# Ten direct tiles fetched row by row by SyncE in stage two of a relational graph convolution

## The chip, the cores and the metric

The kernel runs on one core of a Trainium2 chip. The metric is the device time of one execution in microseconds. Engine names are those of the profile: PE (TensorE matmuls), PEld (its weight loads), DVE (VectorE), ACT (ScalarE), POOL (GpSimd) and SP (SyncE). A name with q behind it is the sequencer of that engine, and SPq holds the transfers that SyncE issues.

## What is computed

There are 12,500 nodes with 64 features, and 200,000 edges, each with a source, a target, one of 64 types and a weight. The edges come sorted by target. Cut to what matters:

```python
W = jnp.einsum('rb,bio->rio', comp, basis)            # one 64x64 matrix per type
msg = node_feats[src] * norm                          # one row of x per edge
s = segment_sum(msg, etype * N + dst, R * N).reshape(R, N, -1)
h = relu(jnp.einsum('rni,rio->no', s, W) + bias)
res = relu(node_feats @ res_w.T + res_b)
y = h + res
out = layernorm(x + batchnorm(y))
```

## The kernel before

The 200,000 edges are cut into 1,563 tiles of 128. They are treated in two ways.

**Direct tiles** (`DIRECT_TILES` = 520, the first ones): the raw rows of x of a tile's sources are gathered, summed by PE for each pair (target in a narrow window, type), and multiplied by the type matrices afterwards. **Table tiles** (the other 1,043): stage one has made a table of every node's row times every type's matrix in DRAM (`message_table`, 98 node tiles of 2 MB), and a table tile gathers the finished products from it.

**Stage one** makes the table. For each of 98 node tiles PE makes eight units of 1,024 columns, ACT and DVE copy them out of PSUM by turns, and SP stores each unit (L322). Beside that POOL gathers the direct tiles: `gather_direct` (L381 to L395) gathers a batch of `BATCH` = 5 tiles, one indirect transfer (L392) per tile, into one of `RING` = 6 places in `h_arena`. SP stores each batch to the DRAM tensor `x_direct` (`store_direct`, L327). SP's order is written out by hand: eight unit stores, then one batch store, and so on (L330 to L338). POOL has `BATCHES` = 104 batches and the table 98 tiles, so the last six batches are stored with no table tile beside them. From `BATCHES` every engine also takes how many batch stores it must wait for (SP L342, DVE L851). Once the table and the batches are stored (L340 to L342), each engine reads two flags from SBUF into registers (`modes`, L296 and L297) and stage two begins. DVE clears the part of `h_arena` in which the ring was (L852) ahead of its first selection.

**Stage two** has `TURNS` = 65 turns of four quarters (q = 0 to 3). In each quarter POOL gathers one group of four table tiles (`gather_table`, L434), and PE does `sum_group` (L498) for the group and then `sum_pair` (L521) for two direct tiles. Once a turn PE transforms the direct sums of the turn before with 64 small matmuls (L535), in two halves, ahead of the pairs of q = 0 and q = 1. The gathered rows have 16 slots, four groups: POOL may start group n when the window of group n - 4 has been summed (L427). For the direct tiles SP loads two tiles of `x_direct` per quarter into `direct_x` (`load_direct`, L349), 260 loads in all. The load of quarter q of turn i waits until PE has summed the pair of quarter q one turn earlier (L348), and PE's pair waits for its load (`direct_loaded`). DVE makes the selection matrices (L869, L891) and adds the windows to the result (L884, L905). DVE reads window starts from SBUF into registers with one load for several values (`load_bases`, L876).

**Behind stage two** come the batch norm, the layer norm and 13 stores of the output (L359).

Of the kernel before, what the change touches and what calls it, by code (L numbers as in the profile page):

```python
# [33 lines left out]
P = 128  # L34
N_NODES = 12500
N_EDGES = 200000
F = 64
# [5 lines left out]
NODE_TILES = -(-N_NODES // P)  # L43
NODES_PADDED = NODE_TILES * P
# [5 lines left out]
GROUP = 4  # L50
# [3 lines left out]
QUADS = 4  # L54
# [4 lines left out]
PAIR = 2  # L59
DIRECT_PER_TURN = PAIR * QUADS  # L60
TURNS = EDGE_TILES // (SLOTS + DIRECT_PER_TURN)
DIRECT_TILES = TURNS * DIRECT_PER_TURN
FIRST_GROUP = DIRECT_TILES // GROUP
BATCH = 5
BATCHES = DIRECT_TILES // BATCH
RING = 6
RING_AT = 2 * ROW
ROWS_AT = RING_AT + RING * BATCH * F
# [6 lines left out]
ZERO_COLUMNS = 2048  # L75
RES_CHUNKS = TURNS - 1
RES_NODES = NODES_PADDED // RES_CHUNKS
assert DIRECT_TILES % (GROUP * BATCH) == 0 and BATCHES >= NODE_TILES and RES_NODES * RES_CHUNKS == NODES_PADDED
assert 0 <= GROUPS - FIRST_GROUP - TURNS * QUADS < QUADS

WINDOW = 128
# [24 lines left out]
def gnn_program(nc, x_rows, x2T, src_cols, type_cols, dst_cols, dst_flat, weight_cols, basis2, compT,  # L106
                bias_col, res_wT, res_b_col, gamma_col, beta_col, out):
    f32, bf16, i32 = mybir.dt.float32, mybir.dt.bfloat16, mybir.dt.int32
# [3 lines left out]
    with ctx:  # L112
        def sb(name, shape, dt):
            return ctx.enter_context(nc.sbuf_tensor(name, shape, dt))

        def sem(name):
            return ctx.enter_context(nc.semaphore(name))
# [8 lines left out]
        x_direct = nc.dram_tensor("x_direct", [P, DIRECT_TILES * F], f32).ap()  # L126
# [22 lines left out]
        direct_x = y_stage[:, 4096:4608].rearrange("p (q c) -> p q c", q=QUADS)  # L149
# [8 lines left out]
        w_high = sb("w_high", [P, ROW], bf16)  # L158
# [2 lines left out]
        wide_select = w_high[:, :].bitcast(f32).rearrange("p (k n) -> p k n", k=GROUP)  # L161
        wide_iota = w_mid[:, 0:2 * WIDE].bitcast(f32)

        w_pairs = sb("w_pairs", [P, REL_PAIRS, F], f32)

        x_hm = sb("x_hm", [P, 2, P], bf16)
# [54 lines left out]
        direct_gathered = [sem(f"direct_gathered_{s}") for s in range(RING)]  # L221
        direct_stored = [sem(f"direct_stored_{s}") for s in range(RING)]
        direct_loaded = [sem(f"direct_loaded_{q}") for q in range(QUADS)]
        pair_selected = sem("pair_selected")
        pairs_summed = sem("pairs_summed")
        pairs_evacuated = sem("pairs_evacuated")
# [57 lines left out]
        def stage(t, u):  # L284
            s = (t % 2) * UNITS + u
            return y_stage[:, s * UNIT:(s + 1) * UNIT]

        def wait(engine, semaphore, value):

            if not isinstance(value, int) or value > 0:  # L290
                engine.wait_ge(semaphore, value)

        def modes(engine):

            engine.wait_ge(flag_ready, 1)
            group_span = engine.value_load(span_max[0:1, 0:1], min_val=0, max_val=N_NODES)  # L296
            direct_span = engine.value_load(span_max[0:1, 1:2], min_val=0, max_val=2 * N_NODES)  # L297
            return group_span, direct_span

        def table_stored(engine):  # L300
            for s in range(2 * UNITS):
                engine.wait_ge(stored[s], 16 * (NODE_TILES // 2))

        @block.sync
        def _(sp):
            sp.dma_start(direct_src[:, 0:FIRST_COLUMNS], src_cols[:, 0:FIRST_COLUMNS]).then_inc(s_direct_first, 16)
            sp.dma_start(basis_sb, basis2).then_inc(s_basis, 16)
            sp.dma_start(xT[:, 0:2 * P], x2T[:, 0:2 * P]).then_inc(s_x, 16)
            sp.dma_start(type_i, type_cols).then_inc(s_edges, 16)
            sp.dma_start(dst_i, dst_cols).then_inc(s_edges, 16)  # L310
            sp.dma_start(row_index[:, :], src_cols).then_inc(s_edges, 16)
            sp.dma_start(xT[:, 2 * P:NODES_PADDED], x2T[:, 2 * P:NODES_PADDED]).then_inc(s_x_rest, 16)
            sp.dma_start(dst_rows, dst_flat[0:GP * GJ * GE].rearrange("(p n) -> p n", p=GP)).then_inc(s_rows, 16)
            sp.dma_start(dst_last, dst_flat[GP * GJ * GE:N_EDGES].unsqueeze(0)).then_inc(s_rows, 16)
            sp.dma_start(dst_direct, dst_flat[0:DIRECT_TILES * P].rearrange("(p n) -> p n", p=TURNS)).then_inc(s_rows, 16)
            sp.dma_start(weight[:, :], weight_cols).then_inc(s_weight, 16)

            def store_tile(i, t):
                for u in range(UNITS):

                    sp.wait_ge(act_free if u % 2 == 0 else dve_free, 4 * i + 2 * t + u // 2 + 3)
                    sp.dma_start(table_tiles[2 * i + t, :, u * UNIT:(u + 1) * UNIT],  # L322
                                 stage(t, u)).then_inc(stored[t * UNITS + u], 16)

            def store_direct(b, s, lap):
                sp.wait_ge(direct_gathered[s], 16 * BATCH * (lap + 1))
                sp.dma_start(x_direct[:, bass.ds(b * BATCH * F, BATCH * F)],  # L327
                             direct_rows[:, s, :, :].rearrange("p k f -> p (k f)")).then_inc(direct_stored[s], 16)

            store_tile(0, 0)  # L330
            with sp.Fori(0, NODE_TILES // RING) as lap:
                for s in range(RING):
                    store_tile(RING // 2 * lap + (s + BEHIND) // 2, (s + BEHIND) % 2)
                    store_direct(RING * lap + s, s, lap)
            for b in range(NODE_TILES // RING * RING, BATCHES):
                if b + BEHIND < NODE_TILES:
                    store_tile((b + BEHIND) // 2, (b + BEHIND) % 2)
                store_direct(b, b % RING, b // RING)  # L338

            table_stored(sp)  # L340
            for s in range(RING):
                sp.wait_ge(direct_stored[s], 16 * len(range(s, BATCHES, RING)))  # L342
            group_span, direct_span = modes(sp)
            with sp.If((group_span < WINDOW) & (direct_span < NARROW)):
                def load_direct(i):
                    for q in range(QUADS):

                        wait(sp, pairs_summed, QUADS * (i - 1) + q + 1)  # L348
                        sp.dma_start(direct_x[:, q, :],  # L349
                                     x_direct[:, bass.ds((i * DIRECT_PER_TURN + q * PAIR) * F, PAIR * F)]  # L350
                                     ).then_inc(direct_loaded[q], 16)

                load_direct(0)
                with sp.Fori(1, TURNS) as i:
                    load_direct(i)

            for b, (n0, m, k) in enumerate(BLOCKS):
                sp.wait_ge(z_ready_even if b % 2 == 0 else z_ready_odd, b // 2 + 1)
                sp.dma_start(out[n0:n0 + m * k, :].rearrange("(p k) f -> p (k f)", k=k),  # L359
                             z_buf[0:m, b % ZS, 0:k * F]).then_inc(z_stored[b % ZS], 16)  # L360
            for s in range(ZS):
                sp.wait_ge(z_stored[s], 16 * len(range(s, len(BLOCKS), ZS)))

        @block.gpsimd
        def _(pool):
# [15 lines left out]
            def gather_direct(b):  # L381
                s = b % RING
                if b == 0:
                    pool.wait_ge(s_direct_first, 16)
                elif b * BATCH == FIRST_COLUMNS:
                    pool.wait_ge(s_direct_src, 16)
                if b >= RING:
                    pool.wait_ge(direct_stored[s], 16 * (b // RING))
                pool.sem_inc(wait_carrier, 1)
                for k in range(BATCH):  # L390
                    t = b * BATCH + k
                    pool.indirect_dma_start(  # L392
                        out=direct_rows[:, s, k, :], out_offset=None, in_=x_rows,
                        in_offset=bass.IndirectOffsetOnAxis(ap=direct_src[:, t:t + 1], axis=0),
                    ).then_inc(direct_gathered[s], 16)  # L395

            for b in range(BATCHES):
                gather_direct(b)
# [55 lines left out]
            for b, (_, m, k) in enumerate(BLOCKS):  # L454
                if b % 2 == 1:
                    s = b % ZS
                    pool.wait_ge(inverse_ready, b + 1)
                    z = z_buf[0:m, s, 0:k * F].rearrange("p (k f) -> p k f", k=k)
                    nc.gpsimd.tensor_tensor(z, z, deviation[0:m, s, 1, 0:k].unsqueeze(2).broadcast_to([m, k, F]),
                                            ALU.mult).then_inc(z_ready_odd, 1)  # L460
# [269 lines left out]
        def _(dve):  # L730
# [119 lines left out]
            for s in range(RING):  # L850
                dve.wait_ge(direct_stored[s], 16 * len(range(s, BATCHES, RING)))  # L851
            nc.vector.memset(hT[:, RING_AT:ROWS_AT], 0.0).then_inc(h_zeroed, 1)  # L852
# [293 lines left out]
```

## Time and profile before

| what | us |
|---|---|
| median of 3 runs (2074.23 to 2076.78) | 2074.63 |
| the profiled execution's own time | 2086.1 |
| its span in the profile | 2084.3 |
| POOL busy, all of the span | 1540.8 (74%) |
| PE busy, all of the span | 1608.8 (77%) |
| mean granted TensorE clock | 0.85 |

Times in the rows are from the start of the span. Register, branch, semaphore and DMA-issuing instructions don't count as busy. In a timeline row the figures are the start, the duration, the engine and line, the operation, how many, and in brackets how long the engine had been idle and what ended that. "issue" is time in which the engine waited for nothing that the profile shows.

### The profile page before, as it was taken

To read this page: it belongs to the slowest core of one execution; us is meant where nothing else is said; L and a number is where in the kernel's file an instruction comes from. 1 tells how busy PE (TensorE), PEld (TensorE's weight loads), DVE (VectorE), ACT (ScalarE), POOL (GpSimd) and SP (SyncE) were. 2 spreads that over 40 slices of the span, in tenths; PEclk is the share of its full clock that TensorE was granted. 3 is DMA by queue.
4 is the path that set the end of the run, shared out by engine and by line. 5 is a ranking of instruction groups with operands and counts; after the bars stand their busy time and mean duration, and the time that the engine had idled before them with its cause. 6 is when DMAs were issued, how large, how long until landed. Compare 5 with 4: busy or idle time off the path is not lost.

```text
span 2084.3 us, 39085 instructions
## 1 busy us (share of the span) xinstructions
PE 1608.8 (77%) x11264; PEld 1057.0 (51%) x11264; DVE 1106.9 (53%) x3162; ACT 420.9 (20%) x585; POOL 1540.8 (74%) x1597
## 2 busy tenths in 40 slices
PE   4898999999991577777778777787878788777754
PEld 2333433333330455666656555565656666666534
DVE  5756765656561454444454554445454454445447
ACT  4333333333330011111111111111111111111123
POOL 6577777777777777777777777777777777777753
PEclk9999999999996798777787899978777777777976
DMA  9999999999995211111111211111111111111111
GB/s 331 336 409 393 398 399 399 398 400 398 399 397 200 44 39 38 40 38 39 38 40 37 40 40 38 40 39 40 37 40 38 39 39 37 40 37 40 39 20 63
DMA packets 163355, 308.07 MB, mean 148 GB/s; under 512 B 38533, under 2 KB 85580, under 8 KB 162990
## 3 DMA queue, kind: packets, MB, share of 16 engines
q1 hardware_dynamic: 111969, 255.67, 31.6%
q0 software_dynamic: 50016, 51.30, 12.6%
q10 hardware_dynamic: 1338, 0.79, 0.1%
q14 instruction: 25, 0.20, 0.0%
q8 instruction: 7, 0.11, 0.0%
HBM read 81.84 MB, written 225.77 MB: 148 GB/s over the span
## 4 chain that ended last, share of the span: by engine, by line
POOL 46%; issue 23%; SPq 14%; DMA 8%; DVE 4%; PE 4%; ACT 1%; DVEq 0%; POOLq 0%; ACTq 0%
POOL gathered_rows L434 43%; SPq L322 11%; DMA message_table<-y_stage 6%; POOL h_arena L392 3%; SPq L327 3%; PE psum L601 1%; DVE y_stage L816 1%; PE psum L483 1%; DMA row_index<-src_cols 1%; DVE y_stage L1040 1%; PE psum L484 1%; PE psum L485 1%; PE psum L535 1%; DMA x_direct<-h_arena 1%; DVE xT L1026 0%
## 5 line engine op out<-in xcount | busy, mean ns | idle before, releaser
L434 POOL DMA_INDIRECT gathered_rows<-message_table,row_index x1043 | 1010.7, 969 | 317.8 <-issue 314.8
L498 PE MATMUL psum<-y_stage,gathered_rows 128*64 128x128 f32 x2086 | 426.8, 321 | 354.9 <-DMA gathered_rows<-message_table,row_index 299.0
L392 POOL DMA_INDIRECT h_arena<-x_rows,direct_src x520 | 498.5, 959 | 178.1 <-issue 150.6
L498 PEld LDWEIGHTS psum<-y_stage,gathered_rows 128*64 128x64 f32 x2086 | 257.0, 154 | 537.6 <-DMA gathered_rows<-message_table,row_index 422.6
L688 ACT COPY y_stage<-psum 128x512 f32<-128x512 f32 x260 | 152.2, 585 | 1185.2 <-PE psum L535 607.3
L521 PE MATMUL psum<-y_stage 128*64 128x256 f32 x2080 | 366.2, 442 | 0.0
L884 DVE TENSOR_TENSOR h_arena<-h_arena,psum 64x128 f32 x261 | 73.0, 280 | 547.9 <-PE psum L498 544.8
L483 PE MATMUL psum<-w_lowhigh,x_hl 128*128 128x512 bf16 x784 | 300.8, 384 | 67.0 <-DVE x_hl L798 33.4
L535 PE MATMUL psum<-y_stage,w_pairs 128*64 128x64 f32 x4160 | 349.3, 260 | 0.0
L535 PEld LDWEIGHTS psum<-y_stage,w_pairs 128*64 128x64 f32 x4160 | 348.2, 175 | 0.2 <-issue 0.2
L816 DVE COPY y_stage<-psum 128x1024 f32<-128x1024 f32 x196 | 239.5, 1224 | 189.4 <-DMA message_table<-y_stage 119.3
L484 PE MATMUL psum<-w_mid,x_hm 128*128 128x512 bf16 x784 | 299.9, 383 | 0.0
L485 PE MATMUL psum<-w_high,x_hm 128*128 128x512 bf16 x784 | 299.5, 382 | 0.0
L869 DVE TENSOR_SCALAR y_stage<-node_iota,dst_key,weight 128x128 f32<-128x128 f32 x1044 | 289.4, 344 | 0.5 <-DVE h_arena L852 0.5
L891 DVE TENSOR_SCALAR y_stage<-key_iota,direct_key,weight 128x512 f32<-128x512 f32 x520 | 275.9, 554 | 17.7 <-issue 15.8
L641 ACT COPY y_stage<-psum 128x1024 f32<-128x1024 f32 x196 | 198.2, 1012 | 402.7 <-DMA message_table<-y_stage 326.1
L521 PEld LDWEIGHTS psum<-y_stage 128*64 128x64 f32 x2080 | 217.3, 160 | 11.8
L483 PEld LDWEIGHTS psum<-w_lowhigh,x_hl 128*128 128x128 bf16 x784 | 76.2, 97 | 243.0 <-issue 128.1
L905 DVE TENSOR_TENSOR h_arena<-h_arena,psum 64x8 f32 x520 | 76.9, 148 | 114.4 <-PE psum L535 105.0
L485 PEld LDWEIGHTS psum<-w_high,x_hm 128*128 128x128 bf16 x784 | 76.9, 98 | 94.7 <-issue 3.3
L484 PEld LDWEIGHTS psum<-w_mid,x_hm 128*128 128x128 bf16 x784 | 76.9, 98 | 64.5 <-issue 2.2
L543 PE MATMUL psum<-xT,res_w 128*64 x128 | 49.6, 486 | 0.0
(83 smaller groups left out, 428.8 us busy)
## 6 DMA issues: line engine op xcount, KB each, us to landing
message_table<-y_stage SPq DMA_DIRECT2D x392, 512.0 KB, 8.2
gathered_rows<-message_table,row_index POOLq DMA_INDIRECT x1043, 2.5
x_direct<-h_arena SPq DMA_DIRECT2D x104, 160.0 KB, 7.9
y_stage<-x_direct SPq DMA_DIRECT2D x260, 64.0 KB, 1.9
h_arena<-x_rows,direct_src POOLq DMA_INDIRECT x520, 5.2
xT<-x2T SPq DMA_DIRECT2D x1, 6144.0 KB, 30.2
out<-y_stage SPq DMA_DIRECT2D x12, 256.0 KB, 2.0
h_arena<-basis SPq DMA_DIRECT2D x1, 2048.0 KB, 8.3
```

Of the source, the lines that this page charges most:

```text
L322: sp.dma_start(table_tiles[2 * i + t, :, u * UNIT:(u + 1) * UNIT], stage(t, u)).then_inc(stored[t * UNITS + u], 16)
L392: pool.indirect_dma_start(out=direct_rows[:, s, k, :], out_offset=None, in_=x_rows, in_offset=bass.IndirectOffsetOnAxis(ap=direct_src[:, t ...
L434: pool.indirect_dma_start(out=gathered_rows[0:rows, slot, :], out_offset=None, in_=table, in_offset=bass.IndirectOffsetOnAxis(ap=row_index ...
L483: nc.tensor.matmul(psum[:, at], x_hl[:, t, :], w_lowhigh[:, at], start=True, stop=False)
L484: nc.tensor.matmul(psum[:, at], x_hm[:, t, :], w_mid[:, at], start=False, stop=False)
L485: last = nc.tensor.matmul(psum[:, at], x_hm[:, t, :], w_high[:, at], start=False, stop=True)
L498: last = nc.tensor.matmul(psum[0:F, q * BANK:q * BANK + width], gathered_rows[0:rows, slot, :], rhs(k, rows), start=(k == 0), stop=(k == t ...
L521: last = nc.tensor.matmul(psum[parity * F:(parity + 1) * F, bank + j * half:bank + (j + 1) * half], direct_x[:, q, j * F:(j + 1) * F], pai ...
L535: last = nc.tensor.matmul(psum[0:F, 6 * BANK:6 * BANK + DIRECT_PER_TURN * NARROW], w_pairs[:, r, :], pair_sums[:, r, :], start=(r == 0), s ...
L816: nc.vector.tensor_copy(stage(t, u), unit_psum(u)).then_inc(dve_free, 1)
L869: last = nc.vector.tensor_scalar(select[:, s, k, :], node_iota[:, 0:WINDOW], dst_key[:, bass.ds(t, 1)], weight[:, bass.ds(t, 1)], ALU.is_e ...
L891: last = nc.vector.tensor_scalar(pair_select[:, q % 2, j, :], key_iota[:, :], direct_key[:, bass.ds(t, 1)], weight[:, bass.ds(t, 1)], ALU. ...
```

## The change

POOL gathers 510 direct tiles (102 batches) in place of 520. The last ten direct tiles, numbers 510 to 519, are fetched in stage two by SP: one transfer for each of their 1,280 rows, from `x_rows` in DRAM to `x_direct` in DRAM, with the node number in a register. The node numbers come to partition 0 of SBUF with one transfer ahead of that. Five node numbers are loaded into registers at a time. Forty rows are fetched between the loads of turn 0 and those of turn 1, and then five behind each load of turns 1 to 62, so 20 a turn. Ahead of the loads of turns 63 and 64, which read the last ten tiles among others, SP waits until every row has landed.

```diff
-BATCHES = DIRECT_TILES // BATCH
+SP_TILES = 10
+SP_ROWS = SP_TILES // 2
+SP_FROM = DIRECT_TILES - SP_TILES
+SP_TURNS = TURNS - 2
+SP_FIRST = P - 2 * (SP_TURNS - 1)
+POOL_TILES = DIRECT_TILES - SP_TILES
+BATCHES = POOL_TILES // BATCH
...
+        row_src = w_high[0:1, :].bitcast(i32)[:, 0:SP_TILES * P]
...
+        s_row_src = sem("s_row_src")
+        row_fetched = [[sem(f"row_fetched_{q}_{k}") for k in range(SP_ROWS)] for q in range(QUADS)]
...
             with sp.If((group_span < WINDOW) & (direct_span < NARROW)):
-                def load_direct(i):
+                sp.dma_start(row_src.rearrange("o (p t) -> o p t", t=SP_TILES),
+                             src_cols[:, SP_FROM:DIRECT_TILES].unsqueeze(0)).then_inc(s_row_src, 16)
+
+                def load_direct(i, q):
+
+                    wait(sp, pairs_summed, QUADS * (i - 1) + q + 1)
+                    sp.dma_start(direct_x[:, q, :],
+                                 x_direct[:, bass.ds((i * DIRECT_PER_TURN + q * PAIR) * F, PAIR * F)]
+                                 ).then_inc(direct_loaded[q], 16)
+
+                def fetch_rows(p, half, q):
+                    nodes = nc.values_load_multi_w_load_instructions(
+                        row_src[0:1, bass.ds(p * SP_TILES + half * SP_ROWS, SP_ROWS)],
+                        engines=[mybir.EngineType.SP], min_val=0, max_val=N_NODES - 1,
+                        skip_runtime_bounds_check_because="sources are node numbers")[1]
+                    for k in range(SP_ROWS):
+                        at = (SP_FROM + half * SP_ROWS + k) * F
+                        sp.dma_start(x_direct[bass.ds(p, 1), at:at + F],
+                                     x_rows[bass.ds(nodes[k], 1), :]).then_inc(row_fetched[q][k], 16)
+
+                for q in range(QUADS):
+                    load_direct(0, q)
+                sp.wait_ge(s_row_src, 16)
+                with sp.Fori(0, SP_FIRST // 2) as c:
                     for q in range(QUADS):
...
-                load_direct(0)
-                with sp.Fori(1, TURNS) as i:
-                    load_direct(i)
+                        fetch_rows(2 * c + q // 2, q % 2, q)
+                with sp.Fori(1, SP_TURNS) as i:
+                    for q in range(QUADS):
+                        load_direct(i, q)
+                        fetch_rows(SP_FIRST - 2 + 2 * i + q // 2, q % 2, q)
+                for q in range(QUADS):
+                    for k in range(SP_ROWS):
+                        sp.wait_ge(row_fetched[q][k], 16 * (P // 2))
+                for i in range(SP_TURNS, TURNS):
+                    for q in range(QUADS):
+                        load_direct(i, q)
```

## Rows read from the trace of the kernel before

**Rows 1.** The chain that ended last, shares of the span by engine.

```profile
POOL 46%; issue 23%; SPq 14%; DMA 8%; DVE 4%; PE 4%; ACT 1%; DVEq 0%; POOLq 0%; ACTq 0%
```

**Rows 2.** Timeline of all engines around the end of stage one.

```profile
639.66 2.51 SPq L322 DMA_DIRECT2D message_table<-y_stage  x2
...
677.81 0.94 POOL L392 DMA_INDIRECT h_arena<-x_rows,direct_src  x1 [0.30 <-issue]
679.06 0.94 POOL L392 DMA_INDIRECT h_arena<-x_rows,direct_src  x1 [0.30 <-issue]
680.31 0.94 POOL L434 DMA_INDIRECT gathered_rows<-message_table,row_index  x1 [0.30 <-issue]
...
683.79 1.66 DVE L852 MEMSET h_arena<- 64x1920 f32 x1 [43.84 <-DMA x_direct<-h_arena]
...
685.38 14.95 SPq L349 DMA_DIRECT2D y_stage<-x_direct  x7
```

**Rows 3.** The table stores of SP, line 322: durations in ns, first and last start.

```profile
L322 SPq DMA_DIRECT2D message_table<-y_stage x392: 332/993/2258, 35.9 to 640.9; - x196
...
DMA to landing us min/median/max: 3.8/8.2/10.8
```

**Rows 4.** POOL's table gathers, line 434: durations min/median/max in ns, starts, waits.

```profile
L434 POOL DMA_INDIRECT gathered_rows<-message_table,row_index x1043: 903/944/1633, 680.3 to 2007.6; - x174
...
  issue: 314.8, 1033
  PE psum L498: 3.0, 10
...
DMA to landing us min/median/max: 2.3/2.5/3.3
```

**Rows 5.** Busy time and count by stretch: PE, PEld, DVE, ACT, POOL; clock, DMA share, GB/s.

```profile
40.00:640.00 600.00, 543.42 (x2334) 211.87 (x2334) 384.64 (x702) 200.96 (x197) 439.88 (x463) 0.99 1.01 392
640.00:687.00 47.00, 0.00 (x0) 0.00 (x0) 2.68 (x5) 0.00 (x0) 35.42 (x39) 0.50 0.35 105
687.00:1010.00 323.00, 245.50 (x2008) 193.05 (x2010) 159.41 (x568) 42.21 (x77) 246.09 (x253) 0.81 0.19 39
```

**Rows 6.** SP's loads of direct tiles, line 349: durations in ns, starts, landing.

```profile
L349 SPq DMA_DIRECT2D y_stage<-x_direct x260: 332/333/485, 685.4 to 1988.1; - x130
L349 SPq FUSED_REGOPS  x256: 46/46/73, 690.5 to 1988.0; - x128
L349 SPq MOVE y_stage<-x_direct x256: 29/29/29, 690.7 to 1988.1; - x128
...
DMA to landing us min/median/max: 1.8/1.9/2.1
```

**Rows 7.** Register loads from SBUF by DVE, line 876, durations in ns.

```profile
L876 DVEq TENSOR_LOAD <-base_row x66: 319/965/980, 686.3 to 2010.6; - x66
L876 DVEq TENSOR_LOAD <-direct_base_row x65: 600/603/615, 710.1 to 2011.3; - x65
```

**Rows 8.** A register load on SP, line 296, and what follows it, in ns.

```profile
L296 SPq TENSOR_LOAD <-span_max x1: 461/461/461, 683.7 to 683.7; - x1
...
L296 SPq FUSED_REGOPS  x1: 172/172/172, 684.2 to 684.2; - x1
```

**Rows 9.** SP's batch stores, line 327, durations in ns.

```profile
L327 SPq DMA_DIRECT2D x_direct<-h_arena x104: 332/1049/1315, 51.2 to 681.5; - x104
```

**Rows 10.** DMA issues: the small load of 128 pieces of 40 bytes.

```profile
direct_src<-src_cols SPq DMA_DIRECT2D x1, 5.0 KB, 1.8
```

**Rows 11.** Timeline of PE: first matmul of the pair of turn 1, q = 0, and of the next group.

```profile
711.24 0.43 PE L521 MATMUL psum<-y_stage 128*64 128x256 f32 x1
...
713.36 0.43 PE L498 MATMUL psum<-y_stage,gathered_rows 128*64 128x128 f32 x2 [0.33 <-DMA gathered_rows<-message_table,row_index]
```

**Rows 12.** What SP waited for, all of the span: us in total, times, longest.

```profile
SPq L349 <- PE psum L521: 1136.6, 256, 7.8
```

More of the change, by code:

```diff
@@ L77 @@
 RES_NODES = NODES_PADDED // RES_CHUNKS
-assert DIRECT_TILES % (GROUP * BATCH) == 0 and BATCHES >= NODE_TILES and RES_NODES * RES_CHUNKS == NODES_PADDED
+assert DIRECT_TILES % GROUP == 0 and POOL_TILES % BATCH == 0 and SP_TURNS * DIRECT_PER_TURN <= SP_FROM
+assert BATCHES >= NODE_TILES and RES_NODES * RES_CHUNKS == NODES_PADDED
 assert 0 <= GROUPS - FIRST_GROUP - TURNS * QUADS < QUADS
@@ L344, in _ @@
             with sp.If((group_span < WINDOW) & (direct_span < NARROW)):
-                def load_direct(i):
-                    for q in range(QUADS):
[L348 to L351, printed above, removed]
-                load_direct(0)
-                with sp.Fori(1, TURNS) as i:
-                    load_direct(i)
+                sp.dma_start(row_src.rearrange("o (p t) -> o p t", t=SP_TILES),
+                             src_cols[:, SP_FROM:DIRECT_TILES].unsqueeze(0)).then_inc(s_row_src, 16)
```

## The prediction

> **What bounds the kernel now.** I read the chain of waits first: it lies on POOL, on what it issues, and on SP's queue in stage one [rows 1]. Then the timeline where stage one ends. The reader should see two things there: POOL goes from its last direct gather to its first table gather without a gap, one gather every 1.25 us (677.81, 679.06, 680.31), and the last table store is behind it already [rows 2]. The table stores were issued up to 640.9 and land in 10.8 at most, so by 651.7 [rows 3]. From 652 on nothing but POOL's remaining direct gathers, and the store of the last batch behind them, holds up stage two. DVE, which clears the ring at 683.79, waited 43.84 us for that store alone [rows 2].
>
> In stage two POOL starts 1,043 gathers between 680.3 and 2007.6: 1327.3 / 1042 = 1.274 us each. Only 10 of them waited for PE, 3.0 us in all [rows 4]. So POOL sets both stages, and the span is 680.3 to the first table gather, 1327.3 from there to the last, and 2084.3 - 2007.6 = 76.7 behind it.
>
> **What it takes away.** Ten gathers of POOL in stage one, from 520 to 510. At the end of the stage POOL runs free at 1.25 us each [rows 2], so the first table gather moves from 680.3 to 667.8, a gain of 10 x 1.25 = **12.5 us**. Two batch stores of SP go with them (104 to 102). The last batch store, DVE's clearing of the ring, SP's first load and PE's first sum hang on the last direct gather, and move by the same 12.5. What is late next? The table's last store, by 651.7: 16 us before 667.8, so it takes none of the gain.
>
> **What it adds: SP's issue time.** The trace has no fetch of one row, so I build it up and bound it. The transfer itself: SP is held 0.333 for a load of 128 pieces in the quiet stage two, 0.332 to 0.485 [rows 6]. Two addresses from registers, where the load has one: twice (0.046 + 0.029) = 0.15 [rows 6]; as an upper end twice (0.172 + 0.029) = 0.40, as after a register load [rows 8]. A fifth of the load of five node numbers: DVE's load of eight values takes 0.60, its load of four 0.965 [rows 7], SP's of one 0.461, and 0.172 for the operation behind it [rows 8]. I take (0.60 + 0.17 + 0.05) / 5 = 0.165, since 0.60 lies between the SP row and DVE's longer one. The ends are 0.461 / 5 = 0.09 and (0.98 + 0.17) / 5 = 0.23. A row then costs SP **0.65 us**, with ends of 0.57 and 1.12. When the queues were full in stage one a batch store held SP 1.049 [rows 9], which would make it 1.68; stage two has a DMA share of 0.19 where stage one had 1.01 [rows 5], so I stay with the row of stage two.
>
> A turn of SP is 20 x 0.65 + 4 x 0.41 = 14.6 us. A turn of POOL is 16 x 1.274 = 20.4. SP idles in most of the turn now (1136.6 us of waiting for PE over 256 loads) [rows 12], and 1,240 rows fit into that. This costs **nothing** while a row takes under (20.4 - 1.6) / 20 = 0.94.
>
> **The forty rows ahead of turn 1.** They delay the load of turn 1, q = 0, for which PE waits. I count in the clock of before; all of this moves by 12.5. SP issues the node numbers' transfer and four loads from 685.4 [rows 2], done at about 687.4, when the numbers have landed as well (a transfer of the same shape took 1.8) [rows 10]. Forty rows are 26 us, to 713.4; the load is issued and lands 1.9 later [rows 6], at 715.5. PE began that pair at 711.24 [rows 11]: it is 4 us late, and the group behind it too. Behind a late window stands POOL: group 9 needs the window of group 5, whose last matmuls began at 713.36, to be done at 713.8 [rows 11]. Group 9's first gather is the 37th, at 680.3 + 36 x 1.274 = 726.2. So POOL has 12.4 us of cover, and **4 of it are used: no cost**. The cover is gone from 0.65 + (12.4 - 4.3) / 40 = 0.85 us a row on, and each hundredth above costs 0.4. In the turns that follow SP catches up, as its quarter takes 3.7 us and POOL's 5.1.
>
> **POOL beside a busier SP.** From 40 to 640 POOL's gathers were busy 439.88 / 463 = 0.950 us each, with SP issuing 496 transfers in the stage (one every 1.3 us) and a DMA share of 1.01 [rows 3, 5, 9]. In stage two they take 246.09 / 253 = 0.973 with one SP transfer in 5 us [rows 5]. The median is 0.944 [rows 4]. So what stretches them in stage two isn't SP or the queues. The change has 24 SP transfers in 20.4 us, close to stage one's rate. Between nothing and stage one's whole excess, 0.006 x 1,043 = 6.3 us, I take nothing, and keep 6.3 for the range.
>
> **Landing.** The row fetches share the DMA engines with POOL's gathers, which land in 2.5 us and are started every 1.27 [rows 4]: transfers overlap, so a landing time isn't an occupation. The Trainium skill (DMA: Bandwidth & Descriptors, Rules for kernel authors and Anatomy of one DMA) speaks against this change: many small transfers should be coalesced, since each has a fixed cost of about 2.0 us. By an estimate from that page 1,280 rows in a row would be 2,560 us, twice the stage. The page also puts most of it to the receipt, which overlaps; the trace agrees with that (2.5 us against one every 1.27).
>
> **At the end.** SP waits until all rows have landed ahead of the loads of turns 63 and 64. Its last fetches come in turn 62, and the load of turn 63 isn't allowed before PE has summed the pair of turn 62, so the wait of some 2 us lies within one turn's lead. No cost.
>
> **Sum.** The profiled execution took 2086.1, 1.8 more than its span; with -12.5 and four terms of nothing it is 2073.6. The median of the runs is 11.5 lower (0.55%); the same term makes it 2074.6 - 12.5 = **2062.1**.
>
> **Rivals.**
> 1. *SP becomes the bound* (slower). Place: the quarter of turns 1 to 62. A row costs more than 0.94 us, SP's loads come late, PE waits, then POOL's slots. At the upper end, 1.12, a turn takes 24.0: 62 x 3.6 = 223, and (1.12 - 0.85) x 40 = 11 at the start, less 12.5: some 2296. At 1.0 it is 62 x 1.2 = 74, and 6, less 12.5: 2143. For it: I don't know how many register operations two 64-bit addresses need, and six more of 0.046 in each row would do. Against it: 0.29 us a row of room over my build-up. 0.11.
> 2. *The rows serialise in the queue* (slower). If a row took its landing time of 1.9 [rows 6] and SP's load stood behind it, a turn would have 24 x 1.9 = 45.6, 62 x 25.2 = 1,562 more: 3624; it decides from 20.4 / 24 = 0.85 a transfer. Against it: gathers overlap by two. It is what the skill's rule on small transfers would come to if nothing overlapped. 0.04.
> 3. *A partial gain*: POOL's gathers stretch by up to 6.3 us in sum, or a row costs 0.85 to 0.92 and the start takes up to 3: 2064 to 2071. 0.11.
> 4. *No gain*: stage one's end is set by something else, or the stretch of POOL is twice that: 2074.6. Against it stand DVE's wait for the batch store alone and the 16 us of distance to the table. 0.04.
> The forecast itself: 0.70.
>
> **How the numbers follow.** About 0.2%, 4.1 us, is what a measurement of this kernel can tell from no change. Faster: forecast, rival 3 but for its upper edge: 0.79. Same: rival 4 and that edge: 0.06. Slower: rivals 1 and 2: 0.15. The range runs from 2058 (forecast, less the 2.6 us by which the runs of before differ, and a little) to 2072 (forecast plus 6.3, plus 3 for the start): it holds the forecast and rival 3, 0.81. The two slower rivals lie outside.
>
> **What would show it.** Right: POOL's first table gather at about 667.8 and its last at about 1995; gathers at 1.27 apart; SP's transfer of a row near 0.33, 14 to 15 us of SP a turn; PE waiting some 4 us once, for the first load of turn 1, and POOL not. Wrong: POOL waiting for PE by many us in all, PE waiting for the loads of `direct_x` in each turn (rival 1), landing of SP's loads far above 1.9 (rival 2), gathers busy well over 0.97 (rival 3).

## The result and the profile after

The changed kernel takes 2254.98 us (median of 4 runs, 2254.25 to 2256.01) where the kernel before takes 2075.7 (four runs now): a ratio of **1.086** (95% interval 1.084 to 1.088). The forecast was 2062.1, in a range of 2058 to 2072. The time that came is that of the first rival: SP has become the bound.

The chain of waits of the changed kernel, against [rows 1]:

```profile
SPq 63%; issue 16%; PE 7%; DMA 6%; DVE 5%; POOL 2%; DVEq 0%; ACT 0%; POOLq 0%; ACTq 0%
SPq L373 32%; SPq L333 12%; SPq L367 10%; DMA message_table<-y_stage 4%; SPq L362 4%; SPq L338 3%; PE psum L557 2%; POOL h_arena L428 1%; PE psum L534 1%; PE psum L571 1%; PE psum L637 1%; POOL gathered_rows L470 1%; DVE y_stage L852 1%; DMA y_stage<-x_direct 1%; DMA row_index<-src_cols 1%
```

POOL had 46% of it and has 2. SP's queue has 63%: 46 in the row fetches (L373), their register loads (L367) and the loads of direct tiles (L362), and 15 in stage one's stores (L333, L338).

Where stage one ends, in the timeline of the changed kernel, against [rows 2]:

```profile
664.44 0.94 POOL L428 DMA_INDIRECT h_arena<-x_rows,direct_src  x1 [0.30 <-issue]
665.69 0.94 POOL L428 DMA_INDIRECT h_arena<-x_rows,direct_src  x1 [0.30 <-issue]
666.93 0.94 POOL L470 DMA_INDIRECT gathered_rows<-message_table,row_index  x1 [0.30 <-issue]
...
670.46 1.66 DVE L888 MEMSET h_arena<- 64x1920 f32 x1 [30.86 <-DMA x_direct<-h_arena]
```

This part came as forecast: the first table gather moved from 680.31 to 666.93, 13.4 us. POOL's table gathers, against [rows 4]:

```profile
L470 POOL DMA_INDIRECT gathered_rows<-message_table,row_index x1043: 938/944/1838, 666.9 to 2177.5; - x174
...
  issue: 287.1, 900
  PE psum L534: 223.5, 143
```

Stage two now runs from 666.9 to 2177.5, 1510.6 us in place of 1327.3. The span thus changed by -13.4 + 183.3 and by -1.8 behind the last gather: +168.1. POOL's median gather is 0.944 as before; what grew is its waiting for PE, from 3.0 us to 223.5 (idle time put down to issue fell with it, from 314.8 to 287.1).

PE, where turn 1 begins, against [rows 11]:

```profile
695.66 2.03 PE L571 MATMUL psum<-y_stage,w_pairs 128*64 128x64 f32 x32
720.31 1.97 PE L557 MATMUL psum<-y_stage 128*64 128x256 f32 x8 [22.62 <-DMA y_stage<-x_direct]
```

PE waited 22.6 us for the first load of turn 1, where 4 had been worked out and POOL's cover was 12.4. The reason is in SP's instructions, lines 373, 367 and 362 (durations in ns, minimum, median, maximum), against [rows 6, 7, 8]:

```profile
L373 SPq MOVE x_direct<-x_rows x2560: 29/29/38, 675.5 to 2150.8; - x197
L373 SPq FUSED_REGOPS  x1280: 55/55/107, 675.3 to 2150.6; - x183
L373 SPq DMA_DIRECT2D x_direct<-x_rows x1280: 520/521/837, 675.6 to 2150.9; - x183
```

```profile
L367 SPq TENSOR_LOAD <-w_high x256: 524/1070/1087, 674.7 to 2146.3; - x128
L367 SPq FUSED_REGOPS  x254: 52/55/74, 679.5 to 2146.2; - x127
```

```profile
L362 SPq DMA_DIRECT2D y_stage<-x_direct x260: 327/342/632, 672.5 to 2165.6; - x130
```

And SP's queue in the order of time, from the first load of turn 1 to the first of turn 2:

```profile
716.48 0.36 SPq L362 DMA_DIRECT2D y_stage<-x_direct  x1
717.81 3.70 SPq L373 DMA_DIRECT2D x_direct<-x_rows  x5
721.80 0.36 SPq L362 DMA_DIRECT2D y_stage<-x_direct  x1
723.62 3.79 SPq L373 DMA_DIRECT2D x_direct<-x_rows  x5
727.69 0.35 SPq L362 DMA_DIRECT2D y_stage<-x_direct  x1
729.52 3.64 SPq L373 DMA_DIRECT2D x_direct<-x_rows  x5
733.46 0.34 SPq L362 DMA_DIRECT2D y_stage<-x_direct  x1
735.63 3.68 SPq L373 DMA_DIRECT2D x_direct<-x_rows  x5
740.05 0.34 SPq L362 DMA_DIRECT2D y_stage<-x_direct  x1
```

SP doesn't wait here: a load follows the last row by 0.3 us, or by 0.7 where a new turn begins. Five rows take 3.7, and 1.3 to 2.2 lie between a load's start and its rows. From the first load of turn 1, 716.5, to the end of the rows, 2151, a turn takes 1434.5 / 62 = **23.1 us**, where POOL needs 20.4. The start of one row to that of the next is 0.77 in the chain of waits (1199.57, 1200.35, 1201.12, 1201.89):

```profile
1199.57 0.52 SPq L373
1200.13 0.06 SPq L373
1200.35 0.52 SPq L373
...
1201.12 0.52 SPq L373
...
1201.89 0.52 SPq L373
```

One more thing has changed, the queues (packets, MB, share of the engines' time). Before, q1 had 111,969 packets and 31.6%, q0 50,016 and 12.6%:

```profile
q1 hardware_dynamic: 152785, 255.76, 31.5%
q0 software_dynamic: 49696, 50.97, 19.1%
```

The queue of SP has 40,816 packets more; 32 for each row transfer of 256 bytes are 40,960, and two batch stores are gone. POOL's packets (q0) are slightly fewer, yet their share of the engines' time rose by half. In nanoseconds of one packet, over the whole span: 12.6% of 16 x 2084.3 us over 50,016 is 84, and 19.1% of 16 x 2252.4 over 49,696 is 139.

### The profile page after: what moved, and what is told of

Same layout as the page of the kernel before. It is cut to its first block, busy times and chain, and to the rows that moved or that the text cites. A ratio compares the mean times of both kernels' runs of the same rounds, so it can differ in the third digit from the quotient of the medians.

```text
span 2252.4 us, 44692 instructions
## 1 busy us (share of the span) xinstructions
PE 1540.5 (68%) x11264; PEld 1044.3 (46%) x11264; DVE 1115.3 (50%) x3162; ACT 421.4 (19%) x585; POOL 1521.2 (68%) x1587
## 3 DMA queue, kind: packets, MB, share of 16 engines
q0 software_dynamic: 49696, 50.97, 19.1%
## 4 chain that ended last, share of the span: by engine, by line
SPq 63%; issue 16%; PE 7%; DMA 6%; DVE 5%; POOL 2%; DVEq 0%; ACT 0%; POOLq 0%; ACTq 0%
SPq L373 32%; SPq L333 12%; SPq L367 10%; DMA message_table<-y_stage 4%; SPq L362 4%; SPq L338 3%; PE psum L557 2%; POOL h_arena L428 1%; PE psum L534 1%; PE psum L571 1%; PE psum L637 1%; POOL gathered_rows L470 1%; DVE y_stage L852 1%; DMA y_stage<-x_direct 1%; DMA row_index<-src_cols 1%
## 5 line engine op out<-in xcount | busy, mean ns | idle before, releaser
L470 POOL DMA_INDIRECT gathered_rows<-message_table,row_index x1043 | 1001.3, 960 | 510.6 <-issue 287.1
L428 POOL DMA_INDIRECT h_arena<-x_rows,direct_src x510 | 488.3, 957 | 175.0 <-issue 145.4
L557 PEld LDWEIGHTS psum<-y_stage 128*64 128x64 f32 x2080 | 173.6, 163 | 633.8 <-issue 467.0
L534 PE MATMUL psum<-y_stage,gathered_rows 128*64 128x128 f32 x2086 | 360.7, 330 | 47.2 <-DVE y_stage L905 38.6
L534 PEld LDWEIGHTS psum<-y_stage,gathered_rows 128*64 128x64 f32 x2086 | 325.4, 174 | 100.6 <-DVE y_stage L905 40.0
L927 DVE TENSOR_SCALAR y_stage<-key_iota,direct_key,weight 128x512 f32<-128x512 f32 x520 | 282.9, 568 | 17.7 <-issue 15.7
L571 PE MATMUL psum<-y_stage,w_pairs 128*64 128x64 f32 x4160 | 277.7, 228 | 0.0
L571 PEld LDWEIGHTS psum<-y_stage,w_pairs 128*64 128x64 f32 x4160 | 277.3, 145 | 0.2 <-issue 0.2
```

The lines of the kernel that those rows point to most:

```text
L428: pool.indirect_dma_start(out=direct_rows[:, s, k, :], out_offset=None, in_=x_rows, in_offset=bass.IndirectOffsetOnAxis(ap=direct_src[:, t ...
L470: pool.indirect_dma_start(out=gathered_rows[0:rows, slot, :], out_offset=None, in_=table, in_offset=bass.IndirectOffsetOnAxis(ap=row_index ...
L534: last = nc.tensor.matmul(psum[0:F, q * BANK:q * BANK + width], gathered_rows[0:rows, slot, :], rhs(k, rows), start=(k == 0), stop=(k == t ...
L557: last = nc.tensor.matmul(psum[parity * F:(parity + 1) * F, bank + j * half:bank + (j + 1) * half], direct_x[:, q, j * F:(j + 1) * F], pai ...
L571: last = nc.tensor.matmul(psum[0:F, 6 * BANK:6 * BANK + DIRECT_PER_TURN * NARROW], w_pairs[:, r, :], pair_sums[:, r, :], start=(r == 0), s ...
L927: last = nc.vector.tensor_scalar(pair_select[:, q % 2, j, :], key_iota[:, :], direct_key[:, bass.ds(t, 1)], weight[:, bass.ds(t, 1)], ALU. ...
```

## The experiments

Theory **SP**: its issue time is the bound of stage two, 23.1 us a turn. The rival, **queue**: the small packets delay SP's loads and POOL's gathers. Each run is compared with the kernel before, on the same chip.

**Only the part that takes work away.** No row is fetched:

```diff
-                with sp.Fori(0, SP_FIRST // 2) as c:
-                    for q in range(QUADS):
-                        fetch_rows(2 * c + q // 2, q % 2, q)
+                sp.dma_start(x_direct[:, SP_FROM * F:DIRECT_TILES * F],
+                             x_rows[0:SP_TILES * P, :].rearrange("(p t) f -> p (t f)", t=SP_TILES)
+                             ).then_inc(row_fetched[0][0], 16)
...
-                        fetch_rows(SP_FIRST - 2 + 2 * i + q // 2, q % 2, q)
```

> Only the part that takes work away: POOL gathers 510 tiles, and SP fetches no row; one bulk transfer of 1,280 rows of x, which aren't the sources' rows, takes the place of the row fetches, so ten direct tiles get wrong rows. Both theories: POOL starts its first table gather 13.4 us earlier (at 666.9, as in the profile after) and stage two is as before, so 2074.6 - 12.5 to 13.4 = 2061 to 2062. If stage two doesn't give the gain back, SP's row fetches alone are the 193 us between this run and the kernel after.

Measured: 2062.38 us, ratio 0.993 (0.9905 to 0.9955). The gain of ten gathers is real (the interval leaves out 1) and comes out whole. The 193 us between this and the changed kernel are the row fetches.

**The node numbers loaded once.** All 1,280 transfers stay:

```diff
-                def fetch_rows(p, half, q):
-                    nodes = nc.values_load_multi_w_load_instructions(
...
+                nodes = nc.values_load_multi_w_load_instructions(
+                    row_src[0:1, 0:SP_ROWS],
...
```

> The 1,280 row transfers stay, but the five node numbers are loaded into registers once and used for all, so the rows are those of wrong nodes. Theory SP (its issue time of 23.1 us a turn is the bound): a turn loses 0.53 + 3 x 1.07 of register loads and some 0.13 beside each, 4.3 us, so 18.9 against POOL's 20.4, and the forty rows take 31 us in place of 41: 2061 to 2064. Rival queue (the 32 small packets of each row transfer delay SP's loads and POOL's gathers on the DMA engines): the packets are the same, so nothing moves, 2245 to 2255.

Measured: 2075.07, ratio 0.9994 (0.9979 to 1.0009). With SP's register loads gone, 180 us of the loss are gone, and the packets are the same 152,785. Theory queue falls as the cause of these 180; but theory SP had 2061 to 2064, and the run stands 12.7 us above the one without fetches.

**Four rows of five.**

```diff
-                    for k in range(SP_ROWS):
+                    for k in range(4):
```

> Four of each five rows are fetched; the fifth tile of each half comes from a bulk transfer with rows of wrong nodes. Theory SP: a turn is 23.1 - 4 x 0.774 = 20.0 us against 20.4 of POOL, just under the threshold, and the load of turn 1 comes about 1 us later than POOL's cover: 2062 to 2068. Rival queue: a fifth of the packets less gives a fifth of the loss back, 2255 - 39 = 2216.

Measured: 2075.52, ratio 0.9993 (0.9979 to 1.0007). A turn of 20.0 us where POOL has 20.4 is enough: a fifth of the rows less gives 179 us back, not 39. Theory SP alone missed here too (2062 to 2068): the same 13 us remain. This run also keeps the right node numbers for its rows, so the repeated nodes of the run before aren't what the 13 us come from.

**Aligned node numbers.** Of the four register loads of a turn one was short. Its place in the tensor is a multiple of 16 bytes (40 bytes a partition and 20 a half, even partitions), the others are off by 4, 8 and 12:

```diff
-                        row_src[0:1, bass.ds(p * SP_TILES + half * SP_ROWS, SP_ROWS)],
+                        row_src[0:1, bass.ds((2 * p + half) * SP_STEP, SP_ROWS)],
```

> The five node numbers of each load start at a multiple of 32 bytes in SBUF; all else as in the kernel after, and the result is complete. Theory: SP's register load takes 1.07 us when its address isn't a multiple of 16 bytes and 0.53 when it is (one of the four in each turn is). All at 0.53 takes 3 x 0.54 = 1.6 us off a turn, 21.5 against 20.4: 2255 - 62 x 1.6 - 3 = 2152. If the length of the load has another cause, or if the rival queue holds: 2250 to 2255.

```profile
L370 SPq TENSOR_LOAD <-w_high x256: 516/523/569, 674.9 to 2047.3; - x128
```

Measured: 2157.99, ratio 1.040 (1.036 to 1.043). All 256 loads are short (in the changed kernel 64 were, those at multiples of 16, and 192 were long), and 97 us of the 180 are won by where the numbers lie. SP is still the bound.

That left the 13 us. Theory **packets**: 16 small pieces a row stretch POOL's gathers. Rival **start**: the forty rows ahead of turn 1 cost it.

**One piece a row.** A count of 61 has no divisor up to 16:

```diff
-                        sp.dma_start(x_direct[bass.ds(p, 1), at:at + F],
-                                     x_rows[bass.ds(nodes[k], 1), :]).then_inc(row_fetched[q][k], 16)
+                        sp.dma_start(x_direct[bass.ds(p, 1), at:at + 61],
+                                     x_rows[bass.ds(nodes[k], 1), 0:61]).then_inc(row_fetched[q][k], 16)
```

> As the run with the node numbers loaded once, but each transfer moves 61 of the row's 64 features, a prime count that can't be cut into 16 pieces (three features of each row come from a bulk transfer of wrong rows). In that run the rows were no longer SP's bound, and still it stood 12.7 us above the one without row fetches. Theory packets: the 16 small pieces of a row, and their 16 counts, load the DMA engines and slow POOL's gathers by 9 ns each; as one piece a row leaves 2 packets in place of 32, the DMA share of stage two goes from 0.34 back to about 0.2, and the time is within 4 us of the run without fetches: 2062 to 2067. Rival start: the forty rows ahead of turn 1 cost it; they stay, so 2073 to 2077. SP's transfer of 0.52 us should become shorter as well if the pieces are what it pays for.

```profile
L369 SPq MOVE x_direct<-x_rows x2560: 29/29/39, 678.7 to 2008.8; - x197
L369 SPq DMA_DIRECT2D x_direct<-x_rows x1280: 532/610/735, 678.8 to 2008.8; - x183
```

Measured: 2108.68, ratio 1.0156 (1.0143 to 1.0169). A miss: the single piece holds SP longer, 0.610 in place of 0.521, so a turn is 20.9 us ((2009.4 - 715.2) / 62) and SP is the bound again. The queues did what was expected, 2 packets a row and POOL's packets back at 12.1%. The time says nothing of the 13 us.

**No rows ahead of turn 1.** The loop of the forty rows is left out.

> As the run with the node numbers loaded once, but the forty rows ahead of turn 1 aren't fetched (they come from a bulk transfer, with wrong rows); the 1,240 others stay. Theory packets: 40 of 1,280 transfers less change little, 2071 to 2075. Rival start: PE's wait of 14 us for the first load of turn 1 goes, and with it the whole 12.7 us: 2062 to 2065.

Measured: 2074.93, ratio 0.9992 (0.998 to 1.0003). PE no longer waits there, and the time is the same. The start isn't it.

**Five tiles.** The rows of one partition are five, fetched in two of the four quarters:

```diff
-SP_TILES = 10
-SP_ROWS = SP_TILES // 2
+SP_TILES = 5
+SP_STEP = 8
...
+                        if q % 2 == 0:
+                            fetch_rows(SP_FIRST - 2 + 2 * i + q // 2, q // 2)
```

> Half of the change: POOL gathers 515 tiles, SP fetches five tiles (640 rows, ten a turn, twenty ahead of turn 1), with the node numbers aligned to 32 bytes; the result is complete. Theory SP: a turn of SP is 10 x 0.774 + 2 x 0.75 + 4 x 0.45 = 11 us against 20.4, so it isn't the bound, and the gain is 5 x 1.25 = 6.2 less what the packets cost. By theory packets half of 12.7 is lost: 0 to -1 us against before, no change. If the residual is due to the start, which has 16 us of rows here and needs 20: -6 us, ratio 0.997.

Measured: 2075.39, ratio 0.9999 (0.999 to 1.0008): the gain of 6.2 is given back, as theory packets had it. SP waits 522 us for PE in this run, so it isn't a busy SP that costs the time.

**One piece, four rows of five, numbers loaded once**, so that SP has room.

> One piece a row again, but four of each five rows, the node numbers loaded once, so that SP isn't the bound: the run with five rows had a turn of 20.8 us, four rows less take some 3.7 off, 17.1 against POOL's 20.4. Three features of each row and the fifth tiles come from a bulk transfer of wrong rows. Theory packets: the 12.7 us that remained in the runs with 16 pieces are POOL's gathers held up by small packets, so here they go: 2062 to 2066. Rival: it is SP's issuing as such, or its use of the descriptor generator, whatever the pieces: 2074 to 2077, as with four rows in 16 pieces.

Measured: 2069.25, ratio 0.9952 (0.9935 to 0.997), against 0.9993 for four rows in 16 pieces. Most of the 13 us are gone, not clearly all; more on this below.

**A complete version with one piece a row.** For six tiles:

```diff
+        x_last = nc.dram_tensor("x_last", [P, SP_TILES * PITCH], f32).ap()
+        x_flat = x_rows.rearrange("n f -> (n f)").unsqueeze(0)
...
-                        sp.dma_start(x_direct[bass.ds(p, 1), at:at + F],
-                                     x_rows[bass.ds(nodes[k], 1), :]).then_inc(row_fetched[q][k], 16)
+                        sp.dma_start(x_last[bass.ds(p, 1), at:at + PIECE],
+                                     x_flat[:, bass.ds(nodes[k] * F, PIECE)]).then_inc(row_fetched[q][k], 16)
```

> A version that is complete: SP fetches six tiles (three rows a quarter, 12 ahead of turn 1), POOL gathers 514. Each row goes as one piece of 67 elements, the row and three more that are never read, into rows of 128 elements of a tensor of its own; the node numbers start at multiples of 16 bytes. Theory packets: nothing is given back, and the gain is 6 x 1.25 = 7.5 us: ratio 0.9964. Rival (SP's issuing as such slows POOL by 10 ns a row): 7.5 less 7.6, ratio 1.000.

Measured: 2067.18, ratio **0.9947** (0.9933 to 0.9961). It is faster than both kernels, by 0.5% against the one before. The busy time of POOL's table gathers and their mean in ns, and the minimum, median and maximum, here and in the run without rows ahead of turn 1 (1,240 rows in 16 pieces):

```profile
L485 POOL DMA_INDIRECT gathered_rows<-message_table,row_index x1043 | 1001.9, 961 | 317.9 <-issue 314.5
L485 POOL DMA_INDIRECT gathered_rows<-message_table,row_index x1043: 903/944/1637, 673.2 to 1991.7; - x174
```

```profile
L471 POOL DMA_INDIRECT gathered_rows<-message_table,row_index x1043 | 1012.6, 971 | 317.8 <-issue 295.9
L471 POOL DMA_INDIRECT gathered_rows<-message_table,row_index x1043: 904/945/1693, 667.0 to 1996.3; - x174
```

The idle time ahead of them is the same; the gathers themselves are longer with the small pieces, by 10.7 us in all, 10 ns in the mean. The median is the same, so it isn't each gather that grows: 203 of the 1,043 take over 0.96 us, where 128 do with one piece. The two profiles can be compared because their mean clock is nearly the same (0.892 and 0.887). At lower clocks the mean is higher without any small piece: 969 ns in the kernel before at 0.850, 967 in the run with eight tiles at 0.863.

The chain of waits differs too, six tiles first:

```profile
POOL 45%; issue 23%; SPq 16%; DMA 7%; PE 4%; DVE 4%; ACT 1%; DVEq 0%; POOLq 0%; ACTq 0%
```

```profile
POOL 34%; issue 19%; DMA 18%; SPq 16%; PE 8%; DVE 4%; ACT 1%; DVEq 0%; POOLq 0%; ACTq 0%
```

With 16 pieces more of the chain runs over the landing of POOL's gathers and PE. POOL waits for PE ahead of 72 gathers there and of 11 here, but never over 0.3 us, which is its gap in any case. And the queues, in the same order, where 11.9% and 21.3% are 79 and 142 ns a packet of POOL over the whole span (in stage two alone, from 720 to 1,900 us, 86 and 186):

```profile
q1 hardware_dynamic: 114033, 255.68, 31.9%
q0 software_dynamic: 49824, 51.10, 11.9%
```

```profile
q1 hardware_dynamic: 151649, 256.07, 33.9%
q0 software_dynamic: 49696, 50.97, 21.3%
```

**Eight tiles** in that version.

> The same version with eight tiles, four rows a quarter and 16 ahead of turn 1, POOL 512. A turn of SP is 16 x 0.95 + 4 x 0.65 + 1.8 = 19.6 us, 0.8 under POOL's 20.4. Theory packets: the gain is 8 x 1.25 = 10 us: ratio 0.9952. If a turn of SP comes out above 20.4 it loses 62 us for each us above; by the rival of the six tiles the ratio is 1.000.

Measured: 2068.45, ratio 0.9951 (0.9935 to 0.9968). As expected in sign and size, and not to be told from six tiles by time. SP still waits 51.6 us for PE in the stage, so it isn't the bound, with little to spare.

The register loads of these two versions say more than the aligned run. Both start at multiples of 16 bytes, the first with three values, the second with four:

```profile
L382 SPq TENSOR_LOAD <-w_high x256: 692/844/1180, 681.7 to 1952.8; - x128
```

```profile
L382 SPq TENSOR_LOAD <-w_high x256: 338/467/829, 677.4 to 1956.7; - x128
```

Three values take longer than four or five (0.844, 0.467, 0.523), so the place isn't the only thing that decides, and fewer values aren't a shorter load.

**A fixed source row**, for its profile.

```diff
-                                     x_rows[bass.ds(nodes[k], 1), :]).then_inc(row_fetched[q][k], 16)
+                                     x_rows[k:k + 1, :]).then_inc(row_fetched[q][k], 16)
```

> As the run with the node numbers loaded once, but the source is a fixed row of x, so that only the destination's address comes from a register (wrong rows). SP's transfer of a row takes 0.521 us with two addresses from registers, DRAM to DRAM; the load of direct tiles, with one, 0.333 to 0.341. If the second address makes the difference, it falls to some 0.34; if the DRAM destination or the shape does, it stays at 0.52. The time stays at 2072 to 2077 in both cases.

```profile
L369 SPq DMA_DIRECT2D x_direct<-x_rows x1280: 517/517/1909, 674.4 to 1938.8; - x183
```

Measured: 0.517 in place of 0.521, at 2072.6 (one run). The second address from a register isn't what makes the transfer longer. The destination in DRAM or the shape is; no run separates them, but two kept durations bear on it. Two transfers from DRAM to DRAM of 32 KB each, in the run with four rows, held SP 0.576 and 0.597, so a short single row isn't needed for it. And the load of the node numbers, from DRAM to one partition of SBUF, held SP 0.656 in the changed kernel, so a destination in DRAM isn't needed either.

## The time and the granted clock

The kernel before was run 58 times beside these, on three chips. Its spans go from 2067.5 to 2083.3, and they go with the mean granted TensorE clock, 0.902 and 0.861 in these two (which of the two moves the other isn't shown): a straight line through all 58 falls by 2.7 us for 0.01 of clock (correlation -0.86). The comparison is sharper against that line. Mean distance of each kernel's runs from it at their own clock, in us, with the standard error of that mean (from its scatter):

| kernel | rows, pieces of each | distance | gathers saved x 1.25 |
|---|---|---|---|
| no row fetched | 0 | -12.0 (0.5) | 12.5 |
| four rows of five, one piece | 1,024, 1 | -11.0 (0.3) | 12.5 |
| eight tiles, complete | 1,024, 1 | -9.3 (0.3) | 10.0 |
| six tiles, complete | 768, 1 | -8.3 (0.6) | 7.5 |
| numbers loaded once | 1,280, 16 | +2.0 (0.8) | 12.5 |
| four rows of five | 1,024, 16 | +1.6 (0.8) | 12.5 |
| no rows ahead of turn 1 | 1,240, 16 | +1.1 (0.6) | 12.5 |
| five tiles | 640, 16 | +1.9 (0.6) | 6.2 |

One line serves all three chips; against its own chip's runs of the kernel before each distance shifts by about 1 us or less. With one piece a row the gain is there to within 2 us. With 16 pieces 8 us are given back for 640 rows and 13.5 to 14.5 for 1,024 to 1,280. So the pieces are shown to be the cause of the 13 us, at the clocks at which these kernels ran (0.882 to 0.902; none of their runs was at a lower clock). How they act is not shown: the rows show that some of POOL's gathers get longer while its packets take longer. A full queue between the two would be an explanation that was only argued. DVE's selection for the direct pairs (`y_stage<-key_iota`) has a part in the long gathers of every version: the gathers that run beside it take 978 ns in the mean with six tiles, and the others 952; in the run without rows ahead of turn 1 it is 988 and 960. Both groups grow, so this doesn't decide it either.

## Why the prediction was wrong, point by point

- **The bound of the kernel before, and what is taken away**: right. 10 x 1.25 = 12.5 was forecast, the first table gather moved by 13.4 (0.9 more than forecast), and the run with that part alone took 2062.38, where the sum had 2062.1.
- **SP's issue time of a row**: the step that failed, and with it the sentence that the 1,240 rows cost nothing. It was put at 0.65 us, with ends of 0.57 and 1.12 and a threshold of 0.94. It came out at (23.1 - 1.6) / 20 = 1.07. The transfer was sized by a load to SBUF, 0.333, and holds SP 0.521. The addresses were nearly right (0.055 + 2 x 0.029 = 0.11 for 0.15). Between these instructions lie 0.14 us a row (0.77 - 0.52 - 0.11) that weren't counted at all. The register load was taken at 0.60 and is 1.07 three times in four. The rows of before gave a warning: DVE's load of four values, at a place off by 8 in its tensor, took 0.965, its load of eight at a multiple of 32 took 0.603 [rows 7]. I chose the shorter. The reason given, that 0.60 lies between two others, isn't one.
- **A turn**: 14.6 us forecast, 23.1 measured. Of the 8.5 between them 5.8 are the rows themselves (20 x 0.774 for 20 x 0.483), 1.0 the register loads with what lies beside them (4.3 for 3.3), and the other 1.7 lie at the loads of direct tiles and the loop, which were taken at 1.6. Over 62 turns that is 62 x (23.1 - 20.4) = 167 of the 183 us by which stage two grew.
- **The forty rows**: 26 us forecast, 40.8 measured (675.6 to 716.4). PE waited 22.6, of which 12.4 were covered: 10 us more. The size of the cover is borne out: the run with the numbers loaded once has PE waiting 14.0 us there, and POOL only 2.9 up to 760.
- **POOL beside a busier SP**: nothing was taken, 6.3 kept as a bound. It is 13 in the runs in which SP wasn't the bound, so the range would have been missed by this alone, with 2075 where it ended at 2072. Stage one's rate of transfers was the wrong measure: those transfers are in large pieces, and here the pieces count.
- **Landing, and the end**: no loss there. The Trainium skill (DMA: Bandwidth & Descriptors, Rules for kernel authors) says to coalesce many small transfers. In sign this case bears it out: the small transfers were dear, by the time for which they held the issuing sequencer. The fixed cost of about 2.0 us, which the Trainium skill (same page, Anatomy of one DMA) gives for transfers that GpSimd issues, overlapped, as forecast: SP issued a row every 0.77 us.
- **The rival**: named with its place, threshold and price (2143 at 1.0 us a row, 2296 at 1.12; the measured 1.07 and 2255 lie between), and given 0.11. The row's issue time was the least known term of the sum, with the threshold at 1.45 times the estimate and the upper end at 1.72; for that 0.11 was too little.

The Trainium skill (DMA: Bandwidth & Descriptors, Why a DMA increments its semaphore by 16 and not by 1) states how many engines a transfer uses: the largest number up to 16 that divides the slowest dimension longer than one, on both sides. The packets agree: 32 for a row of 64 elements, 2 for a row of 61.

## What to carry to other kernels

When work is moved to an idle sequencer, its budget is the period of the loop that it sits in, and each instruction has to be sized by one of the same kind and the same kind of destination, with the gaps between instructions. If the upper end of that sum is above the threshold, the slower case isn't a remote one. The small transfers from DRAM to DRAM were cheaper for the others here as one piece than as sixteen, though they held the issuer longer (0.610 for 0.521).

## What was not expected of the hardware

- A register load of five values by SP takes 0.523 us at places that are multiples of 16 bytes in their tensor (256 of 256 in the aligned run) and 1.07 at others. At such places four values take 0.467, but three take 0.844.
- A row of 61 elements in one piece holds SP 0.610, a row of 64 in 16 pieces 0.521.
- With sixteen pieces of 16 bytes a row POOL's packets take 142 ns in place of 79 over the span, and its gathers 10 ns more in the mean, at a clock of 0.89.
- The span of the kernel before, in which POOL sets the pace, falls by 2.7 us for 0.01 of granted TensorE clock. The spans of the kernels with 16 pieces move by 0.8 or less for 0.01, over clocks of 0.882 to 0.902. Why is open.
